# Attention with two heads per transpose and three tiles in flight, and a sort by matmul instead of scattered transfers

**Trace summary.** How to read it: one execution, slowest core, us unless ns; L and a number is a source line. 1 busy time by engine, 2 the same in 40 slices (tenths; PEclk the granted TensorE clock), 3 DMA queues, 4 the chain that set the end, 5 groups by cost and what they waited for, 6 DMA issues and landing times. The chain is left out here.

```text
span 3558.6 us, 64585 instructions
## 1 busy us (share of the span) xinstructions
PE 2793.8 (79%) x24854; PEld 1952.8 (55%) x24854; DVE 1822.5 (51%) x3479; ACT 1069.3 (30%) x1765; POOL 1185.1 (33%) x979
## 2 busy tenths in 40 slices
PE   5777299688678879958789997778887788766396
PEld 5456289645564569945679994633323233323395
DVE  6364200165732442223657761217988899896122
ACT  2232034200212101122333322125455555543021
POOL 3000445351001113300036650004655566564253
PEclk9867599898776669979999998778889999998598
DMA  5000166410001025510000003001111111110364
GB/s 131 13 2 6 45 156 167 118 25 1 2 9 53 0 76 148 148 46 1 2 3 5 4 8 85 4 13 42 42 41 40 42 45 42 42 44 13 78 157 125
DMA packets 103179, 180.01 MB, mean 51 GB/s; under 512 B 27302, under 2 KB 66906, under 8 KB 99514
## 3 DMA queue, kind: packets, MB, share of 16 engines
q1 hardware_dynamic: 79914, 154.72, 15.6%
q0 software_dynamic: 23040, 22.09, 3.3%
HBM read 153.37 MB, written 23.48 MB: 50 GB/s over the span
## 5 line engine op out<-in xcount | busy, mean ns | idle before, releaser
L2205 POOL TENSOR_TENSOR ms_H<-ms_H,ms_Cs 128x512 f32<-128x512 f32 x384 | 487.7, 1299 | 380.5 <-DVE ms_H L2405 380.5
L2277 PE MATMUL ms_y<-ms_H,ident 128*128 128x512 f32 x768 | 407.1, 644 | 101.6 <-POOL ms_H L2205 91.8
L2342 ACT ACTIVATE ms_dA<-ms_dt,ms_A 128x504 f32<-128x504 f32 x384 | 266.1, 710 | 220.1 <-DVE ms_H L2405 216.5
L2277 PEld LDWEIGHTS ms_y<-ms_H,ident 128*128 128x128 f32 x768 | 135.7, 196 | 353.6 <-POOL ms_H L2205 281.0
L2405 DVE TENSOR_TENSOR_SCAN ms_H<-ms_dA,ms_x 128x512 f32<-128x512 f32 x256 | 296.9, 1200 | 16.0 <-ACT ms_dA L2342 15.8
L1134 POOL TENSOR_TENSOR nw_T<-nw_N,nw_i 128x384 f32<-128x384 f32 x192 | 188.6, 1014 | 101.2 <-DVE nw_N L1248 94.4
L2399 DVE TENSOR_TENSOR ms_x<-ms_w,ms_du 128x512 f32<-128x512 f32 x256 | 163.7, 685 | 49.8 <-PE ms_w L2243 47.9
L1381 PE MATMUL f1e_u<-f1e_xT,f1e_wu 96*128 96x256 f32 x768 | 170.8, 383 | 0.9 <-ACT f1e_xT L1407 0.9
L1381 PEld LDWEIGHTS f1e_u<-f1e_xT,f1e_wu 96*128 96x128 f32 x768 | 147.1, 192 | 21.0 <-issue 1.3
L2405 DVE TENSOR_TENSOR_SCAN ms_H<-ms_dA,ms_w 128x512 f32<-128x512 f32 x128 | 152.5, 1192 | 0.0
L1207 ACT ACTIVATE nw_Q<-nw_p 128x384 f32<-128x384 f32 x192 | 94.4, 492 | 185.5 <-PE nw_p L1153 185.5
(11 more groups left out here) (475 smaller groups left out, 5351.1 us busy)
## 6 DMA issues: line engine op xcount, KB each, us to landing
ms_Cs<-ms_C SPq DMA_DIRECT2D x128, 256.0 KB, 3.2
f1e_wu<-in_f_up SPq DMA_DIRECT2D x16, 1152.0 KB, 7.4
f0e_wu<-in_f_up SPq DMA_DIRECT2D x24, 576.0 KB, 4.0
f0e_wd<-in_f_down SPq DMA_DIRECT2D x24, 576.0 KB, 5.6
f3e_wu<-in_f_up SPq DMA_DIRECT2D x16, 768.0 KB, 5.4
f1e_wd<-in_f_down SPq DMA_DIRECT2D x16, 576.0 KB, 8.4
tok_xt<-in_x SPq DMA_DIRECT2D x16, 480.0 KB, 4.2
f3e_wd<-in_f_down SPq DMA_DIRECT2D x16, 384.0 KB, 5.8
```

Source lines behind the costliest of these rows:

```text
L2205: nc.gpsimd.tensor_tensor(H[:, q % RD], H[:, q % RD], Cs[:, n % RC], ALU.mult).then_inc(s.hc, 1)
L2277: nc.tensor.matmul(py[c][:], R.ident[:], H[:, (n * DC + c) % RD], start=False, stop=(n == NS - 1)).then_inc(s.yy, 1)
L2342: nc.scalar.activation(seqs(dA[:, q % RA])[:, :, 1:], seqs(dts[:, b, c])[:, :, 1:], ACT.Exp, scale=A[:, c, n:n + 1]).then_inc(s.ea, 1)
```

**Timings so far.**

- median of 3 runs: 3559.86 us (3558.5 to 3566.82)
- profiled execution's own time: 3560.41 us
- its span: 3558.6 us
- busy PE / PEld / DVE / ACT / POOL: 79% / 55% / 51% / 30% / 33%
- DMA moved: 180.01 MB, mean 51 GB/s

**Reference program.**

```python
# layer 0 (layer 1: the same with 12 heads of 64, rotary Q and K, causal, zero scores masked)
attn = softmax(einsum('bhnd,bhmd->bhnm', q, k) * scale)       # 32 images, 12 heads, 64 tokens
out  = einsum('bhnm,bhmd->bhnd', attn, v)
# layer 2 (64 landmarks, 64 tokens, so all three kernels are the same matrix A)
V = 1.0 / denom * swapaxes(A)          # denom = max over columns of the column sums; six Newton steps
out = A @ inv(A) @ (A @ v)
# layer 0 ffn: top 2 of 8 experts; layer 3 ffn: top 1 of 8
topk_vals, topk_idx = top_k(router_logits, TOP_K)             # each expert on its tokens, weighted
```

**Change tried.**

`attend` transposes two heads at once: the probabilities of the two slots lie side by side, and the transpose puts the keys of one head on partitions 0 to 63 and those of the other on 64 to 127. `SLOTS`, the weights of V and of the output projection are reordered for it on the host, and `project_heads` writes V so that each head half has its own partitions. The products go to two PSUM banks of their own (`pX`), the probabilities have four buffers, in `R.xn`, and the scores run three tiles ahead. In layers 0 and 1 GpSimd multiplies by the reciprocal sums, and ScalarE alone copies the products. The causal mask is made in two DVE passes with a table of another form. In layer 2 A times V and the square are one matmul of 80 columns, with V copied behind the transposed probabilities by GpSimd, and V is no longer padded to 32. `dispatch` makes the sorted lists with one-hot matrices and an accumulating matmul in place of the table in device memory.

```diff
-SLOTS = [4 * g + j for j in range(4) for g in range(3)]
+SLOTS = [4 * ((2 * i + e) % 3) + (2 * i + e) // 3 for e in range(2) for i in range(6)]
...
 def project_heads(...)
-                            last = nc.tensor.matmul(ps[n % 8][:, 0:half], R.xnT[:, c, t * P:(t + 1) * P],
-                                                    wv[:, c, q * half:(q + 1) * half],
-                                                    start=(c == 0), stop=(c == KC - 1))
+                        for i in range(images):
+                            lo = t * P + (q + i) * SEQ
+                            for e in range(2):
+                                for c in range(KC):
+                                    last = nc.tensor.matmul(ps[n % 8][64 * e:64 * e + 64, i * cols:(i + 1) * cols],
+                                                            R.xnT[:, c, lo:lo + SEQ], wv[:, c, e * cols:(e + 1) * cols],
+                                                            start=(c == 0), stop=(c == KC - 1), skip_group_check=True)
...
 def attend(...)
-        pr = m.sb("pr", [P, 2, 12, SEQ])
-        pt = m.sb("pt", [P, 12, SEQ])
+        pr = R.xn[:].rearrange("p t d -> p (t d)").rearrange("p (a s k) -> p a s k", a=NP, k=SEQ)
+        pt = m.sb("pt", [P, 12, width])
...
-        pT = m.ps("T", [P, 3, 512])
-        pX = m.ps("X", [P, 512])
+        pT = m.ps("T", [P, 2, 512])
+        pX = m.ps("X", [P, 2, 512])
...
+            if keep is None:
+                @block.gpsimd
+                def _(pool):
+                    for t in range(TILES):
+                        pool.wait_ge(s.rc, t + 1)
+                        scaled(nc.gpsimd, t).then_inc(s.pn, 1)
...
                 def turn(t):
                     pe.wait_ge(s.pn, t + 1)
-                    if t >= 1:
-                        pe.wait_ge(s.oA, t)
-                        pe.wait_ge(s.oV, t)
-                    for sl in range(12):
-                        last = nc.tensor.transpose(pT[0:SEQ, sl // 4, (sl % 4) * P:(sl % 4 + 1) * P],
-                                                   pr[:, t % 2, sl], R.ident[:])
+                    if t >= 1 and keep is not None:
+                        pe.wait_ge(s.g, t)
+                    elif t >= 1 and vw == SEQ:
+                        pe.wait_ge(s.oT, t)
+                    for i in range(6):
+                        last = nc.tensor.transpose(pT[:, i // 3, (i % 3) * P:(i % 3 + 1) * P],
+                                                   pr[:, t % NP, 2 * i:2 * i + 2].rearrange("p a k -> p (a k)"), R.ident[:])
...
+                def square(t):
...
+                    for i in range(6):
+                        for e, b in ((0, 0), (1, 1), (0, 1), (1, 0)):
+                            at = slice(64 * e, 64 * e + 64)
+                            last = nc.tensor.matmul(pX[64 * b:64 * b + 64, e, i * width:(i + 1) * width],
+                                                    pt[at, 2 * i + b, 0:SEQ], pt[at, 2 * i + b], start=True, stop=True,
+                                                    skip_group_check=True)
...
-                scores(0)
-                scores(1)
-                for t in range(TILES):
-                    turn(t)
-                    if t + 2 < TILES:
-                        scores(t + 2)
-                    apply(t)
+                for t in range(3):
+                    scores(t)
+                for t in range(TILES):
+                    if t + 3 < TILES:
+                        scores(t + 3)
+                    turn(t)
+                    if keep is None:
+                        apply(t)
+                    else:
+                        square(t)
...
                 for t in range(TILES):
+                    if t + 2 < TILES:
+                        exps(t + 2)
                     act.wait_ge(s.t, t + 1)
-                    for b in range(2):
-                        last = nc.scalar.activation(
-                            pt[64 * b:64 * b + 64].rearrange("p (q s) n -> p q s n", q=3),
-                            pT[0:SEQ].rearrange("p q (s b n) -> p q s b n", b=2, n=SEQ)[:, :, :, b], ACT.Copy)
-                    last.then_inc(s.eA, 1)
+                    nc.scalar.activation(pt[:, :, 0:SEQ].rearrange("p (q m) n -> p q m n", q=2),
+                                         pT[:, :, 0:half].rearrange("p q (m n) -> p q m n", n=SEQ), ACT.Copy).then_inc(s.eA, 1)
...
 def dispatch(...)
-                        nc.gpsimd.indirect_dma_start(tab, bass.IndirectOffsetOnAxis(ap=slot[:, k, t:t + 1], axis=0),
-                                                     pair[:, k, t], None).then_inc(s.sc, 16)
...
+                for j in range(N):
+                    pe.wait_ge(s.at, j // TILES + 1)
+                    last = nc.tensor.matmul(po[:, 0:2 * C], at[:, j], put[:, j].rearrange("p a c -> p (a c)"),
+                                            start=(j == 0), stop=(j == N - 1))
```

More of the change, by code:

```diff
@@ L374, in project_heads @@
     G = len(outs)
-    cols = V.shape[2]
-    halves = 2 if cols > 512 else 1
-    half = cols // halves
+    cols = V.shape[3]
+    halves = 2 if 2 * cols > 512 else 1
+    images = 2 // halves
     table, pairs = turn if turn else (None, [(g, g + 1) for g in range(0, G, 2)])
@@ L423, in _ @@
                         pe.wait_ge(s.v, n - nT - 7)
-                    for c in range(KC):
-                        if n < nT:
-                            g, b = order[n]
+                    if n < nT:
+                        g, b = order[n]
+                        for c in range(KC):
                             last = nc.tensor.matmul(ps[n % 8][:], w[:, c, g * P:(g + 1) * P],
@@ L429, in _ @@
                                                     start=(c == 0), stop=(c == KC - 1))
[L430 to L434 removed]
+                    else:
+                        t, q = divmod(n - nT, halves)
+                        for i in range(images):
+                            lo = t * P + (q + i) * SEQ
+                            for e in range(2):
+                                for c in range(KC):
+                                    last = nc.tensor.matmul(ps[n % 8][64 * e:64 * e + 64, i * cols:(i + 1) * cols],
+                                                            R.xnT[:, c, lo:lo + SEQ], wv[:, c, e * cols:(e + 1) * cols],
+                                                            start=(c == 0), stop=(c == KC - 1), skip_group_check=True)
                     last.then_inc(s.mm, 1)
@@ L486, in _ @@
                     t, q = divmod(n, halves)
-                    dst, src = V[:, t, q * half:(q + 1) * half], ps[(nT + n) % 8][:, 0:half]
+                    dst = V[:, t, q:q + images]
+                    src = ps[(nT + n) % 8][:, 0:images * cols].rearrange("p (b n) -> p b n", b=images)
                     if bT is None:
@@ L490, in _ @@
                     else:
-                        nc.vector.tensor_tensor(dst, src, bv[:, q * half:(q + 1) * half], ALU.add).then_inc(s.v, 1)
+                        nc.vector.tensor_tensor(dst, src, bv[:].unsqueeze(1).broadcast_to([P, images, cols]), ALU.add).then_inc(s.v, 1)
 def project_out(nc, R, tag, aT, G, wO, bO):
@@ L554, in attend, with each, banks @@
         pS = m.ps("S", [P, 4, 512])
-        pT = m.ps("T", [P, 3, 512])
-        pX = m.ps("X", [P, 512])
+        pT = m.ps("T", [P, 2, 512])
+        pX = m.ps("X", [P, 2, 512])
         Sv = pS[:, :, 0:3 * SEQ]
-        with phase(nc, tag, "s", "tri", "p", "pe1", "mxd", "ex", "pn", "t", "eA", "pv", "pv0", "oA", "oV", "v", "z", "g") as (block, s):
+        half = 6 * SEQ
+        def each(ap):
+            return ap.rearrange("p j (g k) -> p j g k", k=SEQ)
+        def banks(ap):
+            return ap.rearrange("p (j g) -> p j g", j=4)
+        with phase(nc, tag, "s", "tri", "p", "mxd", "ex", "pn", "t", "eA", "pv", "oT", "oX", "v", "sums", "g", "vc", "z", "ow", "rc") as (block, s):
             if causal is not None:
@@ L629, in _ @@
-                scores(0)
-                scores(1)
-                for t in range(TILES):
-                    turn(t)
-                    if t + 2 < TILES:
-                        scores(t + 2)
-                    apply(t)
+                    if t >= 1:
+                        pe.wait_ge(s.oX, t)
+                    for b in range(2):
+                        for i in range(6):
+                            for e in range(2):
+                                at = slice(64 * e, 64 * e + 64)
+                                if vw == SEQ:
+                                    out = (pX, pT)[b][at, e, i * SEQ:(i + 1) * SEQ]
+                                else:
+                                    o = 64 * e + vw * (i % 2)
+                                    col = (i // 2) * P + b * SEQ
+                                    out = pX[o:o + vw, e, col:col + SEQ]
+                                last = nc.tensor.matmul(out, V[at, t, b, i * vw:(i + 1) * vw], pt[at, 2 * i + b],
```

(151 more changed lines are left out.)

148 lines of the change are left out of this document (56 added, 92 removed).

**Predicted.** TensorE with one wait was to bound layers 0 and 1, DVE layer 2. 3560 - 18 - 44 - 48 - 50 + 20 = 3420, plus 10 for badly filling loops: 3430 us, range 3385 to 3480.

**After the run.** Run time went down by 5.1%.

The kernel takes 3380.88 us (median of 4, 3376.95 to 3387.39) against 3563.14 us of the kernel before on the same chip: ratio 0.9491, 95% interval 0.9469 to 0.9513, 182 us faster. That is beyond the lower end of the forecast range, 3385. They sum to minus 177 us; the rest of the program is some 4 us longer in the profile after.

What follows compares the result with a forecast made beforehand.

Steps and rivals of the forecast that it cites:

- the price of the value projection: Value projections ahead of the loops: each head half of each image by itself, twice the columns streamed, plus 20 us.
- the time TensorE needs for a tile in layers 0 and 1: Attention loops: TensorE with one wait sets layer 0 at about 5.8 us a tile, layer 1 at about 7.5.
- the limit named for layer 2: Layer 2's attention loop: DVE with its seven passes sets about 7.3 us a tile, minus 48 us.
- an allowance for loops that fill badly: Attention loops: 10 us added to the sum for loops that fill worse than a chain on paper.
- The loops, forecast at minus 110 us: Attention loops of layers 0, 1 and 2: minus 18, minus 44 and minus 48 us.
- the overlap of three tiles: Attention loops: products get their own banks, so that three tiles overlap; no size of its own.
- the 2 put down: GpSimd's multiply in two loops: about 2 us for 768 elements, by its 1014 ns for 384, fitting under the period.
- The forecast's minus 18 us: Layer 0's attention loop: the saving in all, with TensorE setting about 5.8 us a tile.
- Sorting, forecast at minus 50 us: Sortings: DVE and short matmuls replace scatters and the table's trip through memory, minus 32 us in layer 0, 18 in layer 3.

**Why the prediction was wrong in its size.**

The change was forecast at 130 us faster, to 3430 us, in a range of 3385 to 3480; it brought 182 us, to 3381. The direction held, and so did the places where the time was won, the attention loops and the sorting. Three steps failed: the price of the value projection, the time TensorE needs for a tile in layers 0 and 1, and the limit named for layer 2. In the profiles the two kernels are 173 us apart, 43 more than forecast: 29 from the value projection, 11.5 from the loops and 10 from an allowance for loops that fill badly that was not needed, less 3.5 for the sorting and 4 for the rest of the program.

**The value projection, forecast at plus 20 us, gave minus 9.** This is the largest miss, 29 us by itself, and without it the time would have lain in the range. V is made by matmuls of its own ahead of each loop. Each head half of each image now has its own matmul, which in layers 0 and 1 streams twice the columns in all. The forecast let the two column halves of the array (output partitions 0 to 63 and 64 to 127) overlap only in part. They overlap fully: in layer 1 twice the instructions of 384 columns pass in 41.0 us where half of them took 40.9. When both were sent to the same column half, the three V parts took 41.4, 82.3 and 21.1 us instead of 20.7, 41.0 and 10.8, and the whole 3455.6 us. The Trainium skill says the same on its page "TensorEngine Tiling (Array Packing)", section "Key Properties": different tiles of the array load and multiply in parallel. By that rule the trace agrees, 41.4 us serial against 20.7. The forecast also names no term for layer 2, whose V is no longer padded from 16 to 32 features a head, which halves its part from 20.3 to 10.6 us.

**The loops, forecast at minus 110 us, gave minus 121.5, by errors that in part cancelled.** Before, each tile's transposes waited for the last copy of the tile before, so transposes, two evictions, products and copies ran one after the other: 7.30, 10.30 and 10.40 us a tile. What the parts of the change were worth:

- With the transposes issued twice and the eviction made in two, as many as before, the kernel took 3436.75 us (one run): halving them is worth 56 us, of which the loops of the two profiles show 49.
- With every engine in its old order, scores two tiles ahead and the transposes waiting for the copies again, it took 3410.89 us: new order, third tile and free banks are worth 30 us together (19 in the loops of the profiles), and 102 of the 121.5 us stay. The forecast put the overlap of three tiles beside the shorter work; the shorter work did most of it.
- With the multiply back on DVE it took 3380.34 us against 3380.88: taking 957 ns a tile off DVE is worth nothing that can be measured, as DVE did not set these loops.

These prices do not add up to the loops' gain, nor need they: a wait that one part removes can be covered by another. The rest was not tried apart: the mask in fewer passes, the products sent to alternating halves, and V and the square in one matmul in layer 2. The traces show that the last two are not small. At full clock the 48 product instructions of a tile of layer 0 took 1.95 us in the old order and 0.87 in the new one (read in the run with the transposes issued twice); in layer 1 they took 2.21 us before (a hand-over of 0.2 us among them) and 1.6 after. In layer 2 the square and A times V kept TensorE busy for 70.4 us before and 26.8 after, at a lower clock.

**Layer 0, forecast at 5.8 us a tile, measured 4.77.** The limit was named rightly, TensorE with one eviction wait: its busy 62.9 us make 3.9 us a tile, plus 0.9 for the wait. The size was wrong: nothing in the forecast lets the products get faster, and the same 768 instructions fell from 34.9 to 22.2 us, though the granted clock fell from 0.67 to 0.56; the transposes fell from 43.9 to 23.8 us. GpSimd's multiply took 1.47 us and not the 2 put down. The forecast's minus 18 us also does not follow from its own 5.8: against 7.30 that is 22 to 24 us over the tiles. Layer 1 likewise, 7.5 forecast and 6.47 measured: its transposes fell from 41.2 to 15.9 us, its products only from 37.6 to 34.3 over the whole loop, its scores from 39.5 to 35.1. There TensorE waited 12.7 us for GpSimd's multiply as well as 15.6 for evictions.

**Layer 2, forecast at 7.3 us a tile and DVE-bound, measured 8.28, and DVE was not the limit.** DVE's passes make 6.0 us a tile (96.5 us in all), so 7.3 was too much for them, and adding them up missed their order. DVE takes the column sums of the last tile, made by TensorE, before it normalises the next, and TensorE needs the normalised tile for the next sums; multiply, transposes, eviction, sums matmuls, maximum, sum, multiply is a ring of 8.26 us in the timeline. It was slowed by the clock: the sums matmuls took 842 ns on average instead of 509 to 562, at a granted clock of 0.66 against 0.95 before. Normalising first, two lines swapped, opened the ring: period 6.05 us, whole 3350.4 us, 30 us better than the change itself. That is now DVE's 6.0 us a tile. How much of these 30 us is the ring and how much the clock, which rose to 0.88 with it, the run does not part. With the ring closed the same loop took 137.9 us at a clock of 0.75 in one profile and 144.8 at 0.66 in another; by an estimate drawn on from these, about half is the clock's.

**Sorting, forecast at minus 50 us, gave minus 46.5.** This step held: 32 and 16 scatters in a row gave way to DVE passes and matmuls of 9.6 us and about 7 us.

So the main cause of the 182 us: the chain of transposes, evictions, products and copies in the three attention loops became shorter, minus 121.5 us, of which halving transposes and evictions is the largest part tried, 56 us. Sorting without device memory adds 46.5 us, and the unpadded V of layer 2 9.7 us.

**What to carry to other kernels.**

Two matmuls of 64 columns that go to different column halves stream twice the columns of one of 128, but here they cost no more time: do not count them as twice the work before one run that sends both to the same half has measured the overlap. Where one engine serves two tiles in a loop, write down for each wait what its releaser waited for, until it closes or ends: adding up busy times finds the limit of an open loop, and a ring is found only so, here worth 30 us for two lines swapped. An order is a property of all engines together: putting TensorE's old order alone into the new loop cost 131 us, all old orders together 30. And before reading a difference of a few us in one loop, compare its granted clock: the same code took 137.9 and 144.8 us in two profiles.

**What the runs showed of the hardware that was not expected.**

The granted clock of TensorE moves between two levels, 1.2 and 2.4 GHz (0.50 and 1.00), within one tile: in layer 0 before, a tile's transposes ran at 0.50, the scores right behind them at 0.95 and its products at 0.98. Over a loop it did not follow how busy TensorE was. Layer 0's loop went from 0.67 (busy 76% of the time) to 0.56 (71%) with the change, and with transposes doubled and a longer eviction wait it was at 0.79 (62%), so that 96 more transposes cost TensorE no busy time (61.3 against 62.9 us). Layer 1's rose from 0.68 (65%) to 0.76 (68%). Layer 2's fell from 0.95 (75%) to 0.66 (71%) with the change and came back to 0.88 (69%) when the ring was opened; and the very same loop was at 0.66 in one profile and at 0.75 in another, 144.8 and 137.9 us long. What decides between the two levels in these loops stays open.

Matmuls in two column halves overlapped by a factor of 2.0 (41.4 to 20.7, 82.3 to 41.0, 21.1 to 10.8 us) with four instructions in a row for each half, so strict alternation was not needed. GpSimd's multiply of 768 elements took 1.47 us, where its subtraction of 384 elements took 1.01 us before.
